# The place of the score matmuls in a step of a two-layer, eight-head attention kernel

## The edit

In each step TensorE issues the same instructions in another order. Before: scores of heads 0 and 1, `attend` of the step two before, the burst, scores of heads 2 and 3, the item. After: the burst, scores of heads 0, 1 and 2, `attend`, scores of head 3, the item. No other engine's program changes.

```diff
                     for step in range(STEPS):
-                        for g in range(2):
-                            scores(u, s, step, g)
-                        attend_before(u, s, step)
                         what = burst_of(s, step, last)
                         if what:
                             group, n = what
...
                             if step == BURST_STEP + 1:
                                 pe.wait_ge(high_made, high_count(u, s, 3))
                             burst(burst_count(u, s, step) - 1, group, n)
-                        scores(u, s, step, 2)
+                        for g in range(3):
+                            scores(u, s, step, g)
+                        attend_before(u, s, step)
                         scores(u, s, step, 3)
                         item = item_at(s, step, last)
                         if not item:
```

## The computation

```python
b, c, n = 8, 256, 1024                       # 8 heads of 32 channels
h = _group_norm(xf, gn_gamma, gn_beta)       # 32 groups of 8 channels
qkv = jnp.einsum('oc,bcn->bon', w_qkv, h) + b_qkv[None, :, None]
q, k, v = jnp.split(qkv, 3, axis=1)          # each to (b, 8, 32, n)
sim = jnp.einsum('bhdi,bhdj->bhij', q, k) * scale
attn = jax.nn.softmax(sim, axis=-1)
out = jnp.einsum('bhij,bhdj->bhid', attn, v)
out = out.transpose(0, 1, 3, 2).reshape(b, hidden, n)
out = jnp.einsum('oc,bcn->bon', w_out, out) + b_out[None, :, None]
return out.reshape(b, c, height, width) + x
```

## Baseline

| | |
|---|---|
| median of 3 runs | 2960.04 us (2957.35 to 2960.5) |
| profiled execution, its time and span | 2960.5 us, span 2958.1 us |
| mean granted TensorE clock | 0.958 |
| PE / DVE / ACT / POOL busy | 2642.0 (89%) / 1981.2 (67%) / 1747.8 (59%) / 1728.8 us (58%) |
| stretch 1100 to 2070 us: PE / DVE / ACT / POOL busy of 970 us | 892.47 / 720.90 / 655.84 / 715.44 us |
| L511 ACT exponential, 128x512 | x2048, 602 ns each, idle before it 563.0 us, after PE (L711) |
| L437 POOL `pair_sum` | x512, 2367 ns each |
| L856 DVE row maxima of a burst | x512, 2293 ns each |

### Profiler output for the unedited kernel

The page is one execution under the profiler, slowest core; times in us unless marked ns, Lnnn a source line. Parts: engine busy times, 40 slices in busy tenths (PEclk is TensorE's granted clock), DMA queues, the critical chain, the costliest instruction groups (busy, mean ns, idle before and its releaser), DMA issues. The chain is left out here.

```text
span 2958.1 us, 71090 instructions
## 1 busy us (share of the span) xinstructions
PE 2642.0 (89%) x26258; PEld 1436.1 (49%) x26258; DVE 1981.2 (67%) x2256; ACT 1747.8 (59%) x3076; POOL 1728.8 (58%) x1146
## 2 busy tenths in 40 slices
PE   3699899999999898999999999999699999997989
PEld 1344444444444444454444444444345445553986
DVE  5777777778777777777777777775356555553434
ACT  1366666666667666666666667666455565655202
POOL 3376777777677776777777677777722323322230
PEclk8799999999999999999999999999899999998989
DMA  4000111010110100111001110101000000001432
GB/s 164 23 23 24 33 30 30 23 24 23 27 41 23 24 23 24 37 30 25 23 24 25 29 37 23 24 23 37 1 1 1 1 1 1 1 1 27 111 91 113
DMA packets 76685, 92.09 MB, mean 31 GB/s; under 512 B 14528, under 2 KB 47296, under 8 KB 75968
## 3 DMA queue, kind: packets, MB, share of 16 engines
q1 hardware_dynamic: 76352, 87.37, 11.2%
HBM read 28.33 MB, written 8.39 MB: 12 GB/s over the span
## 5 line engine op out<-in xcount | busy, mean ns | idle before, releaser
L437 POOL TENSOR_TENSOR pair_sum<-probs 128x1024 f32<-128x1024 f32 x512 | 1212.0, 2367 | 589.0 <-ACT probs L511 587.3
L856 DVE TENSOR_REDUCE part_max<-quad_ps 128x4 f32<-128x2048 f32 x512 | 1174.1, 2293 | 429.8 <-PE quad_ps L701 425.5
L511 ACT ACTIVATE probs<-ring_ps 128x512 f32<-128x512 f32 x2048 | 1123.0, 602 | 563.0 <-PE ring_ps L711 563.0
L711 PE MATMUL ring_ps<-q_stack,k_stack 97*128 97x256 f16 x4096 | 647.2, 279 | 126.2 <-ACT probs L511 79.8
L723 PE MATMUL avs_ps<-probs,v_keys 128*32 128x256 f32 x8224 | 565.7, 394 | 7.5 <-POOL pair_sum L437 2.4
L711 PEld LDWEIGHTS ring_ps<-q_stack,k_stack 97*128 97x128 f16 x4096 | 333.9, 99 | 409.1 <-ACT probs L511 181.5
L1159 POOL TENSOR_TENSOR prob_part<-prob,prob_part 128x1024 f16<-128x1024 f32 x64 | 136.1, 2126 | 385.4 <-ACT prob_part L1219 385.4
L723 PEld LDWEIGHTS avs_ps<-probs,v_keys 128*32 128x32 f32 x8224 | 218.3, 111 | 220.1 <-issue 112.1
L728 PE MATMUL avs_ps<-pair_sum,ones 128*32 128x256 f32 x4112 | 320.7, 384 | 0.0
L701 PE MATMUL quad_ps<-k_high,q_high 32*128 32x512 f16 x2048 | 207.0, 394 | 36.7 <-DVE part_max L856 36.7
L1305 PE MATMUL s_ps<-ks,qs 128*128 128x512 f16 x768 | 181.3, 387 | 14.0 <-DVE qs L1372 7.8
(11 more groups left out here) (249 smaller groups left out, 3596.4 us busy)
## 6 DMA issues: line engine op xcount, KB each, us to landing
q_stack<-q_high SPq DMA_DIRECT2D x256, 64.0 KB, 2.0
k_stack<-k_high SPq DMA_DIRECT2D x256, 64.0 KB, 2.0
style<-style_in SPq DMA_DIRECT2D x16, 1024.0 KB, 10.6
X<-x_in SPq DMA_DIRECT2D x8, 1024.0 KB, 15.5
q_stack<-q_low SPq DMA_DIRECT2D x128, 64.0 KB, 2.0
k_stack<-k_low SPq DMA_DIRECT2D x128, 64.0 KB, 2.0
out<-X SPq DMA_DIRECT2D x8, 1024.0 KB, 4.0
probs<-w_in SPq DMA_DIRECT2D x2, 1024.0 KB, 8.7
```

What stands on the lines that cost most here:

```text
L437: nc.gpsimd.tensor_tensor(pair_sum[step % 2][:], probs_of[:, :, 0:QUARTER], probs_of[:, :, QUARTER:2 * QUARTER], ALU.add).then_inc(add_don ...
L511: nc.scalar.activation(probs[step % 4][:, g, :], bank_of(s, step, g, is_last(u)), ACT.Exp, scale=HEAD_SCALE).then_inc(act_free, 1)
L711: last = nc.tensor.matmul(out[:, kb * QUARTER:(kb + 1) * QUARTER], k_stack[s][0:MAX_ROW + 1, g, j * P:(j + 1) * P], q_stack[s][0:MAX_ROW + ...
L856: nc.vector.reduce_max(part_max[:, :, i, half], quad_ps[:], AX.X).then_inc(quad_free, 1)
```

## Forecast, written ahead of the run

The prediction took TensorE, nearly always busy in the multi-head layers, as the bound, so its waits lengthen the run. Added waits of 185 us less 80 us removed gave 105 us more: 3065 us, between 2960 and 3160; slower 0.80.

## Timing with the edit

Run time went up by 2.5%.

The changed kernel takes 3032.32 us (median of 4 runs, 3027.43 to 3037.24) against 2959.29 us on the same chip: 73 us more, a ratio of 1.0247 with a 95% interval of 1.0226 to 1.0269.

What follows compares the result with a forecast made beforehand.

Steps and rivals of the forecast that it cites:

- Steps without a large item gain 0.31 us each, 80 us in all: In steps without a large item, TensorE's 0.31 us wait for the bank of s2 goes: 256 times, about 80 us gained.
- The third score waits 0.84 us behind each of 120 Q and K items, 101 us: Third score behind a Q or K item waits 0.84 us while ScalarE, then VectorE read its bank: 120 times, about 101 us.
- Output items cost 0.25 us each, 16 us: Behind output items, whose bank VectorE alone reads, the new order should cost 0.25 us each, 16 us in all.
- The copy of the accumulator delays the fourth exponential: Every fourth step ScalarE's 0.58 us copy precedes the fourth exponential, which gates next step's s2: some 80 times, about 48 us.
- The T bank is released late behind VectorE's inversion, 20 us: Behind the accumulator's copy, VectorE's inversion, its last transpose alone 0.45 us, delays the T bank's release: about 20 us.
- The two terms of ScalarE's copy and VectorE's inversion: Added TensorE waits: about 48 us from ScalarE's copy of the accumulator, about 20 us from VectorE's inversion delaying the T bank.
- The main term: The third score's wait for its bank behind 120 Q and K items, 0.84 us each: about 101 us.

## Review

### Why the kernel became slower, and where the forecast sum was off

The kernel became 73 us slower (2959.3 to 3032.3 us) because the third score of a step now follows an item after only a burst and two scores, while its PSUM bank, which the item filled, is still being read. (An item is the piece of other work at the end of a step that takes a ring bank of its own: half of a Q, K or V projection, an output projection, a transpose of maxima called T, or group statistics.) Behind a Q or K item ScalarE reads it for 0.69 us and VectorE after it for 0.75 us, and TensorE waits: in the timeline the score starts 0.87 us after it was due. Two runs show that this is the main cause: with `attend` put back ahead of the third score in only the 120 steps behind such items the kernel took 2944.5 us, 0.34% less than the kernel before on the same chip, and with VectorE's pass cut to 64 of 512 columns (the rest of it left out) and the order left as changed it took 2968.3 us, 64 us less than the changed kernel.

The forecast was slower, 3065 us between 2960 and 3160. Point by point:

- *Steps without a large item gain 0.31 us each, 80 us in all, since the score no longer waits for an exponential.* The wait was read rightly, the gain too large. A plain step fell from 3.17 to 2.85 us, and the score's wait for the exponential, 65.7 us between 300 and 2000 us before, was gone. But T steps and steps with a copy of the accumulator gained about 0.25 us, and a step with group statistics nothing, since the burst waits there 0.4 us for the row maxima: 52 us in all, leaving out one step of each unit, with the norm's copy below. Another 19 us were gained in the two steps where one unit passes to the next, for other reasons: TensorE waited 37 us instead of 43 for the load of the stacked operands, and spent 41 us instead of 66 at half clock.
- *The third score waits 0.84 us behind each of 120 Q and K items, 101 us.* The mechanism was right. In 105 of them the step grew by about 0.96 us, 100 us in all. About 0.1 us of it is no wait for the bank: a burst starts 0.31 us after an item's last matmul, a score 0.21 us after, and the V steps, with no such wait, grew by 0.1 us too. The 15 first Q steps of a unit became shorter by 0.76 us on average, 11 us given back, 89 us net. Two things did this. TensorE's wait ahead of that item, before the change for GpSimd's split of h, fell from 1.76 to 1.11 us; the likely reason, not tested, is that the output steps ahead of it are longer. And behind the wait of 1.76 us TensorE ran at half clock in ten of the 15 units, where the step took 7.60 us, and 5.97 us in the other five; after the change it stayed at full clock in all of them, at 6.29 us. These ten times 1.63 us, 16 us, are the clock's, for which the forecast had no term.
- *Output items cost 0.25 us each, 16 us.* Too small: 0.45 us on average, 29 us; the first of the four, at a step with the accumulator's copy, 0.75.
- *The copy of the accumulator delays the fourth exponential and with it the third score of the next step, some 80 times 0.6 us, 48 us.* This term failed. ScalarE does wait for `attend` ahead of the copy, 48.6 us in the 1700 us from 300 to 2000, but TensorE hardly notices: in the whole run all score waits for an exponential are 5.9 us in 19 waits. The forecast charged the copy's full 0.58 us to TensorE and left out that a score, the burst and two more scores run meanwhile. Steps with a copy and no item became shorter, 3.32 to 3.06 us.
- *The T bank is released late behind VectorE's inversion, 20 us.* The wait exists (13.0 us in 31 waits), but the gain in the same steps is larger: 4.14 to 3.89 us.
- *Not foreseen:* VectorE's copy of the norm's parameters, two columns wide, in each of 15 units. It lies in step 4 of the unit's second group. It went from 0.55 to 2.21 us, the row maxima behind it came late, and a burst waited 1.38 us. With the three copies written as sums over one element each took 0.14 us, that step fell from 4.29 to 2.85 us, and the kernel took 3011.7 us: 20.6 us of the 73 came back.

So errors of both signs cancelled. The two terms of ScalarE's copy and VectorE's inversion, 68 us, were mostly not there, and 30 us came back, in part from the clock, in the first Q steps and where a unit passes to the next. Against that the other steps without a large item gained 28 us less than reckoned, and output items, V items and the norm's copy cost 36 us more. The main term was well read; that the total came out near is in part luck.

The two halves of the change don't add. The burst moved to the front alone took 2955.0 us, no change (ratio 1.0001, 0.9991 to 1.0011); the third score moved ahead of `attend` alone took 3320.5 us, 12.4% more; both together 2.5% more. The early burst lets VectorE finish its row maxima before it is asked for an item's bank (the wait for a T bank is 0.42 us with both moves and 2.2 us with the third score's alone), and the burst with two scores fills the time of the exponential that a score waits for (5.9 us of such waits in the whole run with both moves, 45.6 us between 300 and 2200 us with the third score's alone). Alone the early burst gains 0.32 us in plain steps and loses it where VectorE has more to do: bursts then wait 81.8 us in the same 1700 for the row maxima. Not all of the 3320 us is waiting: with the third score's move alone TensorE spent 205 us of the steps at half clock, against 100 before. At the price seen in the first Q steps of the kernel before, 1.63 us for 3.4 us at half clock, these 105 us cost an estimated 50 of the 367 us lost; how the rest divides among the waits stays open.

### What to carry to other kernels

With a small ring of buffers, count for each writer how much work lies between the filling of a bank and the next writing of that bank, and compare it with the whole time of the readers, one after the other: here 1.08 us of matmuls against 1.89 us from the item's last matmul to the end of VectorE's pass. Do it for every kind of tile in the ring, not for the commonest one alone: the order that suits the plain steps cost more in 120 others. Two moves in one order change each other's price, so measure them apart, and then try the order by kind of step: here that turned 2.5% slower into 0.3% faster.

### What the hardware showed that was not expected

VectorE's copy of 128x2 elements, started while GpSimd's add was running, ended when the add ended: it took 2.21 us in the changed kernel, where it began 0.17 us into the add of 2.36 us (1109.75 to 1111.96, the add to 1111.94), and 0.55 us in the kernel before, where it began 1.85 us into the add. Written as a sum over an axis of length one it took 0.14 us. The Trainium skill, page "SBUF — State Buffer", section "SBUF: two separate sides", says that VectorE, in some of its instruction modes, and GpSimd take a shared pair of ports for a whole instruction, and that the one that comes second is blocked until then. This case's trace agrees: the copy outlasted the add by 0.02 us, and the sum did not wait. The new order made this copy dearer only because it moved it from the end of an add to its beginning; VectorE's copy of the projection biases, 128x4, went the other way, from 1.93 to 0.44 us.
